# Order of the loads in SyncE's queue, and the engine of the late correction, in a kernel of two recurrences, attention and experts

### Which function is being tuned?

```python
# B, T, D = 4, 256, 256
def model(x):
    q_trace = fitzhugh_nagumo(cond, x)      # 256 steps of RK4, each with 4 times tanh(q) @ coupling.T
    x = x + attention(q_trace)              # causal, 16 heads of 128, over all 256 positions
    h = gru(cond, x)                        # 256 steps: h @ W_hh, sigmoid, sigmoid, tanh
    return x + experts(h)                   # RMS norm, router, top 4 of 32 experts, and a shared one

def derivative(q, p, drive):
    dq = q - q ** 3 / 3 - p + drive + tanh(q) @ coupling.T + bias
    dp = 0.08 * (q + 0.7 - 0.8 * p)
```

### What does the change do?

SyncE's queue waits for the buffer of `wo` and loads it behind the load of `wbuf` and the copies of V, and no longer ahead of them. Three `left` operations and the addition that gave `rest16`, four in all on GpSimd, become three on VectorE, where one fused operation does the work of the last two. VectorE's first lies in stage 0 and the others in stage 1.

```diff
             for G in range(last_head):
                 g, par, j = G % NH, G % 2, by_block(G)
                 cols = slice(TW * j, TW * j + TW)
-                if G >= 2:
-                    sp.wait_ge(out_mm, G - 1)
-                sp.dma_start(m.wo[par][:], a["wo"][:, g, :]).then_inc(wo_loaded[par], 16)
                 if G + 2 < last_head:
                     nxt = (G + 2) % NH
                     sp.wait_ge(v_mm, G + 1)
                     sp.dma_start(m.wbuf[par][:]...).then_inc(m.w_loaded[par], 16)
...
                 for b in range(B):
                     sp.dma_start(m.V[at:at + TW, g, TW * j // P, b, :], m.vrow[par][TW * b:TW * b + TW, :]
                                  ).then_inc(v_in[par], 16)
+
+                if G >= 2:
+                    sp.wait_ge(out_mm, G - 1)
+                sp.dma_start(m.wo[par][:], a["wo"][:, g, :]).then_inc(wo_loaded[par], 16)
...
 # GpSimd
-                pool.wait_ge(t32_ready, u + 1)
-                tt(m.left[:], m.T32[(u + 1) % 2][:], m.T16[(u + 1) % 2][:], ALU.subtract).then_inc(left_ready, 1)
-                pool.wait_ge(left_ready, 3 * u + 1)
-                tt(m.left2[:], m.left[:, 0:2, :], m.left[:, 2:4, :], ALU.add).then_inc(left_ready, 1)
...
-                tt(m.left3[:], m.left2[:, 1, :], m.left2[:, 0, :], ALU.add).then_inc(left_ready, 1)
-                pool.wait_ge(left_ready, 3 * u + 3)
-                if u:
-                    pool.wait_ge(rest_done, u)
-                tt(m.rest16[:], m.left3[:], m.left2[:, 1, :], ALU.add).then_inc(rest_ready, 1)
...
 # VectorE, at the end of stage 0
+                left = 0
+                if u <= T:
+                    dve.wait_ge(t32_ready, u + 1)
+                    left = step(tt(m.left[:], m.T32[(u + 1) % 2][:], m.T16[(u + 1) % 2][:], ALU.subtract))
+                return base, left
...
 # VectorE, at the start of stage 1
+                if u <= T:
+                    after(left)
+                    pairs = step(tt(m.left2[:], m.left[:, 0:2, :], m.left[:, 2:4, :], ALU.add))
...
 # VectorE, behind the four operations of the recurrence in stage 1
+                if u <= T:
+                    after(pairs)
+                    fma(m.rest16[:], m.left2[:, 1, :], 2.0, m.left2[:, 0, :]).then_inc(rest_ready, 1)
```

More of the change, by code:

```diff
@@ L85, in allocate_pipeline @@
     m.left, m.left2, m.rest16 = sb("left", [P, 4, S8]), sb("left2", [P, 2, S8]), sb("rest16", [P, S8], BF16)
-    m.left3, m.S12 = sb("left3", [P, S8]), sb("S12", [P, 2, S8])
+    m.S12 = sb("S12", [P, 2, S8])
     m.t1, m.t1z = sb("t1", [P, 2, S8]), sb("t1z", [P, 2, S8])
@@ L212, in pipeline @@
         sem(n) for n in ("q_sb", "k_sb", "v_sb", "exp_sb", "pt_sb", "av_sb", "at_sb", "gi_sb"))
-    state_ready, left_ready, sums = sem("state_ready"), sem("left_ready"), sem("sums")
+    state_ready, sums = sem("state_ready"), sem("sums")
     nmax_ready, rsum_ready, x2_ready = sem("nmax_ready"), sem("rsum_ready"), sem("x2_ready")
@@ L530, in _ @@
             tt = nc.gpsimd.tensor_tensor
-            for u in range(T + 1):
-                pool.wait_ge(t32_ready, u + 1)
-                tt(m.left[:], m.T32[(u + 1) % 2][:], m.T16[(u + 1) % 2][:], ALU.subtract).then_inc(left_ready, 1)
-                pool.wait_ge(left_ready, 3 * u + 1)
-                tt(m.left2[:], m.left[:, 0:2, :], m.left[:, 2:4, :], ALU.add).then_inc(left_ready, 1)
[L537 to L545, removed]
-                tt(m.left3[:], m.left2[:, 1, :], m.left2[:, 0, :], ALU.add).then_inc(left_ready, 1)
-                pool.wait_ge(left_ready, 3 * u + 3)
-                if u:
-                    pool.wait_ge(rest_done, u)
-                tt(m.rest16[:], m.left3[:], m.left2[:, 1, :], ALU.add).then_inc(rest_ready, 1)
[L551 to L559, removed]
@@ new lines, in _ @@
+            for u in range(T):
+                par, i = ring(u)
+                now = m.ring[par][:, i, :, :]
+                pool.wait_ge(state_ready, u + 1)
+                tt(now[:, SUM0, :], now[:, DRIVE, :], now[:, STATE, :], ALU.add).then_inc(sums, 1)
+                pool.wait_ge(sums, 5 * u + 1)
+                tt(now[:, SUM1, :], now[:, SUM0, :], now[:, DRIVE, :], ALU.add).then_inc(sums, 1)
+                pool.wait_ge(v_ready, 4 * u + 2)
+                tt(m.S1[:], m.U[:, 1, 0:3:2, :], now[:, STATE:5:3, :], ALU.subtract).then_inc(sums, 1)
+                pool.wait_ge(sums, 5 * u + 3)
+                pool.wait_ge(v_ready, 4 * u + 3)
+                tt(m.S12[:], m.S1[:], m.U[:, 2, 0:3:2, :], ALU.add).then_inc(sums, 1)
+                pool.wait_ge(sums, 5 * u + 4)
+                tt(m.S2[:], m.S12[:], m.U[:, 2, 0:3:2, :], ALU.add).then_inc(sums, 1)
@@ L687, in stage0, with stage1 @@
                     tt(pair(m.h_lo), hidden(m, u - LAG), pair(m.h_hi), ALU.subtract).then_inc(h_lo_ready, 1)
-                return base
-            def stage1(u, v):
+                left = 0
[3 more added lines that the diff above has]
+                return base, left
+            def stage1(u, v, left):
                 fhn, gru = u < T, v is not None
                 base = 0
+                if u <= T:
+                    after(left)
+                    pairs = step(tt(m.left2[:], m.left[:, 0:2, :], m.left[:, 2:4, :], ALU.add))
                 if fhn:
@@ L779, in _ @@
                 v = gru_step(u)
-                base = stage0(u, a2, slow)
+                base, left = stage0(u, a2, slow)
                 attention(4 * u)
@@ L784, in _ @@
                     argument(U[:, 1, 0, :], DT / 2, U[:, 1, 1, :], 4 * u)
-                base = stage1(u, v)
+                base = stage1(u, v, left)
                 attention(4 * u + 1)
```

### What did one profiled run look like?

One profiled execution on the slowest core, in us unless ns is written; L12 is line 12 of the kernel. 1 busy time (PEld: TensorE's weight loads), 2 busy tenths in 40 slices (PEclk: granted clock), 3 DMA queues, 4 the chain that ended last, 5 costly groups with the idle time before them and its releaser, 6 DMA issues. The chain is left out here.

```text
span 2096.0 us, 67139 instructions
## 1 busy us (share of the span) xinstructions
PE 1588.7 (76%) x22706; PEld 1294.7 (62%) x22706; DVE 1188.9 (57%) x9218; ACT 713.2 (34%) x3852; POOL 562.6 (27%) x2385
## 2 busy tenths in 40 slices
PE   2347777788878787887888888888877877769890
PEld 1236666677767676676767666676766667735550
DVE  7986666676667667765666566666521223453333
ACT  2333333444444344443333343343322222121230
POOL 4443333333333333322332232233200000014005
PEclk9997555887878888887778787777777776569995
DMA  4001211111112112111111111111111110022683
GB/s 155 1 10 36 57 47 49 57 52 55 50 56 58 48 48 59 50 45 48 48 47 48 47 48 47 48 47 48 48 46 47 46 47 9 3 79 72 209 248 109
DMA packets 86382, 124.33 MB, mean 59 GB/s; under 512 B 16608, under 2 KB 59424, under 8 KB 85408
## 3 DMA queue, kind: packets, MB, share of 16 engines
q1 hardware_dynamic: 82976, 111.74, 17.8%
q0 software_dynamic: 3072, 8.39, 1.3%
HBM read 98.05 MB, written 13.63 MB: 53 GB/s over the span
## 5 line engine op out<-in xcount | busy, mean ns | idle before, releaser
L508 ACT ACTIVATE T<-U 128x8 f16<-128x8 f32 x1024 | 214.1, 209 | 677.3 <-DVE U L577 676.8
L264 PE MATMUL bank<-T,C_hi 128*128 128x4 f16 (+1 forms) x4096 | 287.0, 180 | 134.9 <-ACT T L508 132.6
L264 PEld LDWEIGHTS bank<-T,C_hi 128*128 128x128 f16 x4096 | 222.7, 108 | 226.9 <-ACT T L508 164.3
L277 PE MATMUL bank<-h_hi,Whh_lo 128*128 128x64 f16 (+1 forms) x3072 | 301.9, 206 | 23.5 <-DVE h_hi L663 23.5
L277 PE MATMUL bank<-h_hi,Whh_hi 128*128 128x64 f16 (+1 forms) x3072 | 305.6, 208 | 0.0
L294 PE MATMUL bank<-qT,wbuf 128*128 128x128 f32 x512 | 112.8, 354 | 227.7 <-DMA wbuf<-in_wqkv 222.0
L277 PEld LDWEIGHTS bank<-h_hi,Whh_lo 128*128 128x128 bf16 x3072 | 247.2, 110 | 28.9 <-DVE h_hi L663 28.1
L277 PEld LDWEIGHTS bank<-h_hi,Whh_hi 128*128 128x128 f16 x3072 | 252.4, 110 | 1.4
L294 PEld LDWEIGHTS bank<-qT,wbuf 128*128 128x128 f32 x512 | 83.4, 232 | 241.1 <-DMA wbuf<-in_wqkv 234.8
L277 PE MATMUL bank<-h_lo,Whh_hi 128*128 128x64 bf16 (+1 forms) x3072 | 205.2, 207 | 1.8 <-DVE h_lo L687 1.7
L577 DVE SCALAR_TENSOR_TENSOR U<-bank,pair 128x8 f32<-128x8 f32 x256 | 41.9, 164 | 288.6 <-PE bank L264 287.7
(11 more groups left out here) (199 smaller groups left out, 3741.2 us busy)
## 6 DMA issues: line engine op xcount, KB each, us to landing
wbuf<-in_wqkv SPq DMA_DIRECT2D x128, 384.0 KB, 3.4
wo<-in_wo SPq DMA_DIRECT2D x128, 128.0 KB, 2.2
wgu<-in_wgu SPq DMA_DIRECT2D x32, 352.0 KB, 4.0
V<-vrow SPq DMA_DIRECT2D x512, 16.0 KB, 2.3
wdn<-in_wdn SPq DMA_DIRECT2D x32, 176.0 KB
x_exchange<-V SPq DMA_DIRECT2D x4, 1024.0 KB, 13.4
xe<-x_exchange SPq DMA_DIRECT2D x32, 128.0 KB, 2.8
y_exchange<-y SPq DMA_DIRECT2D x32, 128.0 KB, 3.7
```

The source lines that it names most:

```text
L264: last = mm(copies[:, :, B * mo:B * mo + B], w[:, k, P * mo:P * mo + P], x[:, B * k:B * k + B].unsqueeze(1).broadcast_to((P, r, B)), start ...
L277: last = mm(copies[:, :, at + B * mo:at + B * mo + B], w[:, k, D * g + P * mo:D * g + P * mo + P], x[:, B * k:B * k + B].unsqueeze(1).broa ...
L508: f(m.T16[u % 2][:, SLOT[s], :], m.U[:, s, 0, :], ACT.Tanh).then_inc(t16_ready, 1)
```

### How long did it take before?

| | |
|---|---|
| median of 3 runs | 2088.56 us (2085.63 to 2091.11) |
| profiled execution | 2097.69 us, span 2096.0 us |
| TensorE matmul busy | 1588.7 us (76%) |
| VectorE busy | 1188.9 us (57%), 9218 instructions |
| ScalarE, GpSimd busy | 713.2 us (34%), 562.6 us (27%) |
| granted clock of TensorE, mean | 0.784 |
| first and last matmul of the 128 heads' q, k and v | 146.4 and 1722.1 us |
| `wbuf` from issue to landing, median | 3.4 us (384 KB) |
| `wo`, a `V` copy, from issue to landing | 2.2 us, 2.3 us |
| VectorE `pair<-t,U`, 128x16, mean | 173 ns |
| GpSimd `left<-T`, 128x32, mean | 258 ns |

### What did the forecast say?

TensorE, executing in order, was taken to bound the kernel where the change acts. 128 heads times 2.3 us is 294 us, less 8: 286 us off 2088.6, so 1800 us was predicted, range 1700 to 1925.

### Did it help?

The kernel now needs 24.8% less time.

The kernel after takes 1571.22 us (median of 4, 1566.33 to 1574.34) against 2089.84 us; the ratio is 0.7519, interval 0.7496 to 0.7541. That is 519 us, or 25%, less.

A forecast was written before the change was run, and what follows sets the result against it.

The forecast's parts named there:

- that one term of the sum: In the attention heads: each falls from 12.4 us to roughly 10, so 128 heads times 2.3 is 294 us.
- the row at hand: The ring sum's times, two steps per head: 11.74 us with the stall, 8.51 us at full clock without one.
- VectorE's new work: Three operations put on VectorE: about 0.1 us each where it is dense, at most 0.6 us a head.
- The stall, put at about 2.7 us a head: TensorE's waiting in each head, about 2.7 us, some of it covered by the recurrence's own latency.
- The larger part is the clock.: On TensorE: the clock is 0.50 after a stall and still 0.50 three microseconds on, with TensorE busy throughout.
- How much earlier the load goes.: In SyncE's queue: wbuf can go as soon as v_mm allows, about nine stages, some 13 us, earlier.
- the second stall: At probT's product on TensorE: it shrinks too, since the V stores follow wbuf in the queue; no separate size given.
- The late correction: On VectorE: at most 0.3 us a step; two of three operations fall where it waits for TensorE anyway.
- The 8 us charged to the 33 steps: In the first 33 steps, without attention: nothing is won and some 8 us lost.
- GpSimd and the experts: The moved operations leave GpSimd, which is not the bound; the expert part stays as it is.
- The strongest way to the other side: Clock stays 0.50, VectorE's dependent chain bounds, 0.3 us over 257 steps eats hidden stalls: 2110 us; chance of slower 0.02.

### Why the prediction had the direction and the mechanism right, and the size wrong

**The main cause.** SyncE's queue waited for the output product of an earlier head before it issued anything for the next ones, so `wbuf` and V landed behind the moment at which TensorE's fixed order reached them. TensorE stood still for 222.0 + 39.5 = 261.5 us before the products of `wbuf` and of V, 2.0 us in each of 128 heads, and ran at 1.2 GHz for several us after it (from 803 to 808 us of the trace, behind one stall). With the order of the queue changed and nothing else, the kernel took 1559.5 us, ratio 0.7477 (0.7431 to 0.7523). That is all of the gain.

**The forecast was 1800 us, 286 us less; measured were 1571.2 us, 519 us less.** Heads began 12.4 us apart before. The forecast took "roughly 10" for after; they begin (1210.3 - 146.2) / 127 = 8.38 us apart. 128 times 4.03 us is 516 us, the whole of the difference. So the step that failed is that one term of the sum, 2.3 us a head where 4.0 were won. Taken from the two profiles, the 4.0 us are about 2.0 us of idle time (262 us over 128 heads) and 2.0 us of the same products in less time (261 us). The 2.3 us thus pay for the idle time and for next to nothing of the clock, though the forecast called the clock the larger part. The term was not read from a row: the row at hand, two steps at full clock and without a stall, said 8.51 us, and the kernel after has 8.20 us at the same place. I added 0.6 us for VectorE's new work and then more, against a part of the stall that might be hidden by the recurrence. But the 8.51 us already held whatever the recurrence hides, and even the forecast's lower end for a head, 8.51 + 0.6 = 9.1 us, lies above the 8.38 us measured. The stall, put at about 2.7 us a head (one head's two waits, 1.24 and 1.45 us, give that), is 2.0 us as the mean of all heads. A stretch that runs as the changed kernel will is a better estimate than a difference of waits with a guess of the overlap.

**"The larger part is the clock."** Too strong, and not shown by the rows that the forecast rested on, which have both the stall and the low clock in one pair of steps. From the two profiles it is 261 us of clock (TensorE's busy time for the same products) and 262 us of idle time. With the loads left late and TensorE given idle products in the stalls (24 ahead of the wait for `wbuf` and 6 ahead of that for V), the kernel took 1921.8 us, 165 us less, at a clock of 0.936; the stall's own share is then the remaining 362 us down to the 1559.5 us of the order alone. One reason why the two splits differ is that faster stages make the stall longer: the load is issued a fixed number of stages ahead of its use, and the stages shrink while the transfer does not (3.4 us in both kernels). An estimate from the trace with idle products bears this out: they take 1.50 + 0.50 us a head and the waits left 115.5 us in all, together up to 2.9 us a head, where the stall was 2.0 us. So the clock's part is between 31% and a half of the gain, and the idle part at least as large.

**How much earlier the load goes.** The forecast let `wbuf` go as soon as the product that forms a head's V has read the buffer, nine stages or some 13 us earlier. It does not go so early: the queue's program puts it directly behind the load of `wo` of the head before, and that still waits for an output product. In the kernel after, that product ends at 603.55 us and `wbuf` is issued at 605.08, right behind `wo` at 604.70. By the program that is eight stages earlier than before; the lead grew from 3.2 to 10.2 us, 7 us more. As a load lands 3.4 us after its issue, this slip cost nothing.

**The clock follows idleness.** Before, it was 0.50 from 802 to 808 us, with TensorE idle in the first of these microseconds and 93% or more busy in each of the others, and 1.00 again from 809 us on. With 24 idle products ahead of each of the two waits and the loads as late as before, it was 1.00 in the stall and behind it, although VectorE's stage updates waited for TensorE no less (361.8 us, for 339.0 us before). The Trainium skill, in "TensorE: Matmul & The Clock Gate", section "What's actually happening", has it that the throttled state is the default and activity releases it; these runs agree, with 0.784 before and 0.957 filled.

**V's copies.** That the second stall would shrink too was right, and it weighs more than its share of the waits suggested. TensorE's wait at V's product was 39.5 us in all before, beside 222.0 us for `wbuf`, because the first wait covered most of it. With V's copies alone put back behind the wait for `wo`, the kernel took 1963.3 us, and 214.6 us of wait stood at V's product.

**The late correction.** The forecast charged VectorE 0.3 us a step at most, which is 77 us over 257 steps. It costs 14 us (2102.4 us with that part alone, ratio 1.0066, interval 1.003 to 1.0102), 0.05 us a step. The forecast's reason, that two of the three operations fall where VectorE waits for TensorE, does not explain this: with the order changed VectorE hardly waits for TensorE, and the three operations cost 12 us there (1571.2 us with both parts, 1559.5 us with the order alone). What the profiles show is that 771 operations more made VectorE busy for only 26.9 us more (1158.7 us with the order alone, 1185.6 us with both), 0.1 us a step: they overlap with others, and one other operation got shorter by 0.05 us (the last section). The 8 us charged to the 33 steps ahead of the attention (0.3 us in each would be 10 us) were not lost either. Over 21 of these steps one took 3.84 us before (the ring's first sums from 58.77 to 139.39 us) and 3.82 us after (59.20 to 139.47 us). The part is a small loss inside a large gain.

**GpSimd and the experts.** GpSimd is not the bound: with its four operations left to it, it was busy 561 us and the kernel took 1559.5 us, for 1571.2 us without them. The part behind the recurrences stayed, 2096.0 - 1837.1 = 258.9 us before, 1572.6 - 1313.4 = 259.2 us after.

**The strongest way to the other side** was that the clock would stay at 0.50 under the denser load. It did not: from 400 to 1000 us it is 1.00 with TensorE busy 98% of the time. The 2110 us given for it were not added up from the 0.3 us a step (77 us); the kernel with VectorE's new work and all the stalls took 2102.4 us.

### What carries over to other kernels?

A queue that waits for one buffer holds back every transfer behind it, so its issues belong in the order in which their conditions come true, not in the order of their use; where two transfers are late, look at both, as the first wait can hide the second (V alone late cost 392 us of the 519 us won; `wbuf` alone late was not run). On TensorE a stall of 2 us cost more than its length here, since the clock fell behind it: look at the granted clock just after each stall, and read what a stall-free stretch of the same work takes before summing waits. Where a part of a change can be run alone, run it: here the second part cost 14 us, and nothing in the total shows that.

### What did the runs show of the hardware that was not expected?

- A stall of 2.1 us at one product was followed by windows at 0.50, with TensorE busy all through them (817.10 us in the kernel after with V's copies alone put back behind the wait for `wo`). But another window with TensorE 40% busy and one of 68% behind it, at 821 to 823 us of the kernel before, stayed at 1.00, and so did the five behind a stall of 1.1 us at the same product of V (806.91 us of that first kernel).
- Idle products of TensorE in a stall made a kernel faster that waited for the same late loads: 1921.8 us for 2087.2 us, with 30 more products in each head.
- A VectorE operation off the critical path changed its length with GpSimd's work. The step's `gru<-gate,hT` took a median of 219 ns in the kernel before and with the order alone, and 165 ns in the kernel after (164 ns with the late correction alone), where GpSimd has no operation beside it. The Trainium skill, in "GPSIMD Engine Reference", section "Specifications", has the two engines share their ways to SBUF, with contention for VectorE's operations of two SBUF inputs. This operation reads two such tiles, and the trace agrees. Whether that gives back a part of what the three new operations cost was not tried.
- Four issues of V's copies took 2.41 us at 605.56 us of the kernel after and 3.39 us at 812.44 us of the one with V's copies put back, so a queue's own time for its issues is a part of the lead that a load needs.
